# A drain instruction as the carrier of TensorE's semaphore increments in a vision transformer with experts

**Profiler page.** How to read it: one execution, slowest core, us unless ns; L and a number is a source line. 1 busy time by engine, 2 the same in 40 slices (tenths; PEclk the granted TensorE clock), 3 DMA queues, 4 the chain that set the end, 5 groups by cost and what they waited for, 6 DMA issues and landing times.

```text
span 926.9 us, 13753 instructions
## 1 busy us (share of the span) xinstructions
PE 630.3 (68%) x3844; PEld 530.4 (57%) x3844; DVE 434.6 (47%) x1077; ACT 335.3 (36%) x657; POOL 511.9 (55%) x540
## 2 busy tenths in 40 slices
PE   5175756778787878787878697869786766766300
PEld 3054345567666766676667666766675765655200
DVE  3824613654555455655564555455555642232201
ACT  1112112334433443454435343534353443443211
POOL 1500174047104775677567756775677667777374
PEclk9657757789977998799879987998799787777655
DMA  4980032144314332543254425431543152434211
GB/s 90 237 306 0 29 99 77 41 116 123 81 52 126 111 98 65 146 126 98 67 144 125 100 66 146 126 97 43 146 127 96 45 148 88 112 94 116 45 26 40
DMA packets 168355, 93.16 MB, mean 101 GB/s; under 512 B 99168, under 2 KB 152416, under 8 KB 168288
## 3 DMA queue, kind: packets, MB, share of 16 engines
q1 hardware_dynamic: 151904, 67.10, 27.4%
q0 software_dynamic: 16384, 25.20, 10.4%
HBM read 45.06 MB, written 47.19 MB: 100 GB/s over the span
## 4 chain that ended last, share of the span: by engine, by line
PE 45%; DVE 19%; POOL 16%; issue 11%; ACT 6%; DMA 2%; SPq 0%; POOLq 0%; ACTq 0%; DVEq 0%
POOL sums L421 9%; PE h_ps L1021 9%; PE y_ps L1036 7%; POOL rows_scratch L407 6%; PE wide_ps L894 6%; PE side_ps L961 3%; PE wide_ps L987 3%; PE turn_ps L1007 2%; PE hidT_ps L1029 2%; DVE twice L836 2%; PE wide_ps L998 2%; PE wide_ps L900 2%; PE wide_ps L968 2%; PE side_ps L932 2%; ACT tanh L512 1%
## 5 line engine op out<-in xcount | busy, mean ns | idle before, releaser
L407 POOL DMA_INDIRECT rows_scratch<-z_parts,place x256 | 247.1, 965 | 260.4 <-DVE place L823 160.4
L421 POOL DMA_INDIRECT sums<-y_scratch,place x256 | 246.9, 964 | 117.5 <-issue 74.4
L836 DVE SCALAR_TENSOR_TENSOR twice<-tanh,h_ps 128x512 f32<-128x512 f32 x96 | 65.8, 686 | 245.1 <-ACT tanh L512 245.1
L1021 PE MATMUL h_ps<-w_hi,rowsT 128*128 x384 | 124.0, 347 | 39.5 <-issue 33.2
L1036 PEld LDWEIGHTS y_ps<-w_sb,hidT 128*128 128x128 f32 x768 | 114.6, 225 | 33.4 <-issue 32.8
L1036 PE MATMUL y_ps<-w_sb,hidT 128*128 x768 | 118.1, 306 | 18.3 <-ACT hidT L518 18.3
L1021 PE MATMUL h_ps<-w_lo,rowsT 128*128 x384 | 113.6, 318 | 0.0
L1021 PEld LDWEIGHTS h_ps<-w_hi,rowsT 128*128 128x128 f32 x384 | 86.5, 225 | 45.7 <-issue 45.1
L505 ACT ACTIVATE rowsT<-turn_ps 128x512 fp32r<-128x512 f32 x96 | 57.5, 599 | 103.0 <-PE turn_ps L1007 102.0
L512 ACT ACTIVATE tanh<-h_ps 128x512 f32<-128x512 f32 x96 | 57.3, 597 | 93.9 <-PE h_ps L1021 93.8
L1021 PEld LDWEIGHTS h_ps<-w_lo,rowsT 128*128 128x128 f32 x384 | 87.1, 227 | 0.1
(11 more groups left out here) (171 smaller groups left out, 912.8 us busy)
## 6 DMA issues: line engine op xcount, KB each, us to landing
rows<-rows_scratch SPq DMA_DIRECT2D x96, 256.0 KB
y_scratch<-y SPq DMA_DIRECT2D x96, 128.0 KB
rows_scratch<-tanh SPq DMA_DIRECT2D x3, 3072.0 KB, 18.4
x_in<-in_x SPq DMA_DIRECT2D x32, 128.0 KB
xi_scratch<-xi SPq DMA_DIRECT2D x16, 256.0 KB, 3.3
hx<-xi_scratch SPq DMA_DIRECT2D x16, 256.0 KB
rows_scratch<-z_parts,place POOLq DMA_INDIRECT x256
sums<-y_scratch,place POOLq DMA_INDIRECT x256
```

The lines of the kernel that those rows point to most:

```text
L407: gp.indirect_dma_start(rows_dram[n], bass.IndirectOffsetOnAxis(ap=place[m % RING][:, r, j:j + 1], axis=0), z_parts[m % 2][:, j // 2, j % ...
L421: gp.indirect_dma_start(y_of[r][:, j // 2, j % 2, :], None, y_dram[m % 3], bass.IndirectOffsetOnAxis(ap=place[m % RING][:, r, j:j + 1], ax ...
L836: ve.scalar_tensor_tensor(twice[:, :, :], tanh[:, :, :], 1.0, halves[:, :, 0, :], ALU.add, ALU.mult).then_inc(S["twice_done"], 1)
L1021: mm = te.matmul(h_ps[:, j * 256:(j + 1) * 256], rowsT[g % 2][:, j * P:(j + 1) * P], w[:, bass.ds(e, 1), :, :].rearrange("d a n h -> d (a ...
```

**Starting point.**

| | before |
|---|---|
| median of three | 927.89 us |
| the profiled execution's own time | 928.65 us |
| its span in the trace | 926.9 us |
| mean granted clock of TensorE | 0.819 |
| PE busy | 630.3 us, 68% |
| PEld busy | 530.4 us, 57% |
| POOL busy | 511.9 us, 55% |
| DVE busy | 434.6 us, 47% |
| ACT busy | 335.3 us, 36% |
| chain that ended last | PE 45%, DVE 19%, POOL 16%, issue 11%, ACT 6%, DMA 2% |

**Reference program.**

```python
emb = einsum('bnk,ek->bne', patches, W) + b + pos_embed
xi  = layernorm(h).reshape(n, c, N)
K, Q, V = Wk@xi + bk, Wq@xi + bq, Wv@xi + bv      # 64 channels, 8 heads
Kh = softmax(K, over tokens); Qh = softmax(Q, over the head's channels)
ctx = einsum('nhks,nhvs->nhkv', Kh, Vh)
h  = h + transpose(Wr @ einsum('nhkv,nhks->nhvs', ctx, Qh) + br + xi)
p  = softmax(layernorm(h) @ gate_w + gate_b); the two best experts, renormalised
h  = h + sum over both of p_e * ((silu(x @ w1[e]) * (x @ w2[e])) @ w3[e])
```

**Change tried.** Every `then_inc` that stood on a matmul now stands on a drain instruction of TensorE, issued right behind that matmul. It is so for all stages: setup, embedding, attention, routing and experts. The matmuls, their order, the waits and the semaphore counts stay as they are.

```diff
...
                     for b in range(2):
                         te.matmul(wide_ps[:, b * 512:(b + 1) * 512], ident[:, :], pos_in[:, :, :].rearrange("p t e -> p (t e)"),
-                                  start=False, stop=True).then_inc(S["emb_ps_ready"], 1)
+                                  start=False, stop=True)
+                        te.drain().then_inc(S["emb_ps_ready"], 1)
...
                 for j in range(GROUP):
-                    mm = te.transpose(turn_ps[:, j * P:(j + 1) * P], rows[g % 3][:, j, :, :].rearrange("p n e -> p (n e)"), ident[:, :])
-                mm.then_inc(S["rowsT_ps_ready"], 1)
+                    te.transpose(turn_ps[:, j * P:(j + 1) * P], rows[g % 3][:, j, :, :].rearrange("p n e -> p (n e)"), ident[:, :])
+                te.drain().then_inc(S["rowsT_ps_ready"], 1)
...
                 for j, e in enumerate(experts[g]):
                     for w, first in ((w_hi, True), (w_lo, False)):
-                        mm = te.matmul(h_ps[:, j * 256:(j + 1) * 256], rowsT[g % 2][:, j * P:(j + 1) * P],
+                        te.matmul(h_ps[:, j * 256:(j + 1) * 256], rowsT[g % 2][:, j * P:(j + 1) * P],
                                        w[:, bass.ds(e, 1), :, :].rearrange("d a n h -> d (a n h)"), start=first, stop=not first)
-                mm.then_inc(S["h_done"], 1)
+                te.drain().then_inc(S["h_done"], 1)
...
                 for j in range(GROUP):
-                    mm = te.transpose(hidT_ps[:, j * P:(j + 1) * P], hid[g % 2][:, j, :], ident[:, :])
-                mm.then_inc(S["hidT_ps_ready"], 1)
+                    te.transpose(hidT_ps[:, j * P:(j + 1) * P], hid[g % 2][:, j, :], ident[:, :])
+                te.drain().then_inc(S["hidT_ps_ready"], 1)
...
                 for j, e in enumerate(experts.pop(g)):
-                    mm = te.matmul(y_ps[:, j * E:(j + 1) * E], hidT[g % 2][:, j * P:(j + 1) * P],
+                    te.matmul(y_ps[:, j * E:(j + 1) * E], hidT[g % 2][:, j * P:(j + 1) * P],
                                    w3_sb[:, bass.ds(e, 1), :].rearrange("h a d -> h (a d)"), start=True, stop=True)
-                mm.then_inc(S["y_done"], 1)
+                te.drain().then_inc(S["y_done"], 1)
...
```

More of the change, by code:

```diff
@@ L873, in setup_first @@
                 for j in range(PATCH):
-                    mm = te.matmul(side_ps[:, j * E:(j + 1) * E], tok_spread[:, j, :], ident[0:E, 0:E], start=True, stop=True)
-                mm.then_inc(S["tok_turned"], 1)
+                    te.matmul(side_ps[:, j * E:(j + 1) * E], tok_spread[:, j, :], ident[0:E, 0:E], start=True, stop=True)
+                te.drain().then_inc(S["tok_turned"], 1)
             def setup_rest():
@@ L880, in setup_rest @@
                 for n in range(4):
-                    mm = te.transpose(side_ps[:, n * E:(n + 1) * E], proj_in[:, n, :, :].rearrange("o d c -> o (d c)"),
+                    te.transpose(side_ps[:, n * E:(n + 1) * E], proj_in[:, n, :, :].rearrange("o d c -> o (d c)"),
                                       ident[0:E, 0:E])
-                mm.then_inc(S["proj_turned"], 1)
+                te.drain().then_inc(S["proj_turned"], 1)
             def embed(m, k, half_step):
@@ L910, in attend_early @@
                     for t in range(BLOCKS):
-                        mm = te.matmul(side_ps[:, 0:P], vals[:, t, :], kT[:, t, :], start=(t == 0), stop=(t == BLOCKS - 1))
-                    mm.then_inc(S["ctx_ps_ready"], 1)
+                        te.matmul(side_ps[:, 0:P], vals[:, t, :], kT[:, t, :], start=(t == 0), stop=(t == BLOCKS - 1))
+                    te.drain().then_inc(S["ctx_ps_ready"], 1)
                 if k == QTURN:
@@ L915, in attend_early @@
                     for t in range(BLOCKS):
-                        mm = te.transpose(wide_ps[:, t * P:(t + 1) * P], qs[:, t, :], ident[:, :])
-                    mm.then_inc(S["qT_ps_ready"], 1)
+                        te.transpose(wide_ps[:, t * P:(t + 1) * P], qs[:, t, :], ident[:, :])
+                    te.drain().then_inc(S["qT_ps_ready"], 1)
                 if k == ATTEND:
@@ L926, in attend_early @@
                             te.matmul(o[:, cols], hx[:, t * P:(t + 1) * P], turn_cols[:, :, :].rearrange("p b e -> p (b e)"), start=True, stop=False)
-                            mm = te.matmul(o[:, cols], qsT[:, t * P:(t + 1) * P], mix[:, :], start=False, stop=True)
-                        mm.then_inc(S["att_ps_ready"], 1)
+                            te.matmul(o[:, cols], qsT[:, t * P:(t + 1) * P], mix[:, :], start=False, stop=True)
+                        te.drain().then_inc(S["att_ps_ready"], 1)
                 if k == LOGITS:
@@ L931, in attend_early @@
                     for t in range(BLOCKS):
-                        mm = te.matmul(side_ps[:, t * 2 * EXPERTS:(t + 1) * 2 * EXPERTS], zT[:, t * P:(t + 1) * P],
+                        te.matmul(side_ps[:, t * 2 * EXPERTS:(t + 1) * 2 * EXPERTS], zT[:, t * P:(t + 1) * P],
                                        gate_cols[:, :, :].rearrange("p b e -> p (b e)"), start=True, stop=True)
-                    mm.then_inc(S["logits_ps_ready"], 1)
+                    te.drain().then_inc(S["logits_ps_ready"], 1)
                 if k == RANK:
@@ L939, in attend_early @@
                     for j in range(COLS - 1):
-                        mm = te.matmul(side_ps[:, (j + 1) * EXPERTS:256], ones_b[:, :],
+                        te.matmul(side_ps[:, (j + 1) * EXPERTS:256], ones_b[:, :],
                                        hot_b[:, j, :].unsqueeze(1).broadcast_to([P, COLS - 1 - j, EXPERTS]), start=False, stop=False)
-                    mm.then_inc(S["rank_ps_ready"], 1)
+                    te.drain().then_inc(S["rank_ps_ready"], 1)
                 if k == BASE:
@@ L945, in attend_early @@
                     te.matmul(side_ps[:, 0:256], tiles_all[:, :], earlier[:, :, :].rearrange("q j e -> q (j e)"), start=False, stop=True)
-                    te.matmul(side_ps[0:EXPERTS, 257:258], upto[:, :], tiles[:, :], start=True, stop=True).then_inc(S["base_ps_ready"], 1)
+                    te.matmul(side_ps[0:EXPERTS, 257:258], upto[:, :], tiles[:, :], start=True, stop=True)
+                    te.drain().then_inc(S["base_ps_ready"], 1)
                 if k == OWNER:
@@ L949, in attend_early @@
                     wait(pe, "ranked", 2 * m + 2)
-                    te.matmul(side_ps[0:1, 258:258 + TILES], ones[0:EXPERTS, 0:1], past[:, :], start=True, stop=True).then_inc(S["owner_ps_ready"], 1)
+                    te.matmul(side_ps[0:1, 258:258 + TILES], ones[0:EXPERTS, 0:1], past[:, :], start=True, stop=True)
+                    te.drain().then_inc(S["owner_ps_ready"], 1)
             def attend_late(m, k):
@@ L960, in attend_late @@
                     for j in range(PATCH):
-                        mm = te.matmul(side_ps[:, 0:COLS], x_cols[:, j, :], w_mean[:, j, :, :].rearrange("p t b -> p (t b)"),
+                        te.matmul(side_ps[:, 0:COLS], x_cols[:, j, :], w_mean[:, j, :, :].rearrange("p t b -> p (t b)"),
                                        start=(j == 0), stop=(j == PATCH - 1))
-                    mm.then_inc(S["mean_ps_ready"], 1)
+                    te.drain().then_inc(S["mean_ps_ready"], 1)
                 if k == KEYS:
@@ L967, in attend_late @@
                     for u in range(2):
-                        mm = te.matmul(wide_ps[:, u * 512:(u + 1) * 512], proj_k[:, :], hx[:, u * 512:(u + 1) * 512],
+                        te.matmul(wide_ps[:, u * 512:(u + 1) * 512], proj_k[:, :], hx[:, u * 512:(u + 1) * 512],
                                        start=True, stop=True)
-                    mm.then_inc(S["k_ps_ready"], 1)
+                    te.drain().then_inc(S["k_ps_ready"], 1)
                 if k == KTURN:
@@ L973, in attend_late @@
                     for t in range(BLOCKS):
-                        mm = te.transpose(wide_ps[:, t * P:(t + 1) * P], kexp[:, t * P:(t + 1) * P], ident[:, :])
-                    mm.then_inc(S["kT_ps_ready"], 1)
+                        te.transpose(wide_ps[:, t * P:(t + 1) * P], kexp[:, t * P:(t + 1) * P], ident[:, :])
+                    te.drain().then_inc(S["kT_ps_ready"], 1)
                 if k in (QUERIES, VALUES):
@@ L986, in attend_late @@
                             t = 2 * r + i
-                            mm = te.matmul(o[:, i * 256:(i + 1) * 256], hx[:, t * P:(t + 1) * P],
+                            te.matmul(o[:, i * 256:(i + 1) * 256], hx[:, t * P:(t + 1) * P],
                                            proj_qv[:, :, :].rearrange("p n c -> p (n c)"), start=False, stop=(i == 1))
-                        mm.then_inc(S["qv_ps_ready"], 1)
+                        te.drain().then_inc(S["qv_ps_ready"], 1)
                 if k == CONTEXT:
@@ L992, in attend_late @@
                     te.matmul(side_ps[:, P:P + 2 * MIXW], ctxT[:, :], wr_cols[:, :, :].rearrange("p b e -> p (b e)"),
-                              start=True, stop=True).then_inc(S["mix_ps_ready"], 1)
```

(6 more changed lines are left out.)

**After the run.** Run time went up by 47.6%.

The changed kernel took 1371.61 us (median of ten, 1364.81 to 1376.68) against 927.94 us before: a ratio of 1.476, 95% interval 1.473 to 1.480, or 444 us more. That is 0.81 us for each of the 546 drains. The profiled execution has a span of 1365.2 us and a mean granted clock of 0.636, against 0.819 before.

What follows compares the result with a forecast made beforehand. The prediction took PE to bound the middle of the kernel. It summed 928 us before, 58 us for stage crossings and 10 us for register loads to about 996 us, range 940 to 1050 us.

Steps and rivals of the forecast that it cites:

- The clock, forecast at nothing: Whole kernel: the lower clock between 1.2 and 2.4 GHz could be granted for longer if gaps grow, which only adds; no time given.
- The register loads, forecast at 10 us: Ahead of project_in: if the drain holds back PE's sequencer, 64 more groups pay for four register loads; a sixth counted, 10 us.
- The full price of 66 us: Ahead of project_in: 64 groups not paying today, times 1.03 us of issue each, before counting only a sixth.
- The restart of the array, forecast at 58 us: Where PE went straight on between stages: lost overlap and weight load come into the open, 96 x 2 x 0.3 = 58 us.
- The 0.3 us for a stage boundary: Between adjacent PE stages: overlap of 0.16 us plus up to 0.156 us of weight load exposed, together about 0.3 us.
- two crossings per group: Stage boundaries on the chain of waits, such as y_ps straight into h_ps: two per group taken as likely, in 96 groups.
- The way to a time that is not slower: On the chain: a cheap drain, 0.05 us, finds slack in idle PE time, about 932 us; chance of within 1% 0.13.

**Why the prediction was wrong.**

The direction was right and the size was not: about 996 us was predicted, at most 1050 us, and 1371.61 us was measured. The main cause of the 444 us is that a drain stops TensorE's sequencer until the array is empty, so that the sequencer can no longer run ahead; the gaps this opens cost time themselves and, together, bring the granted clock from 0.819 to 0.636. After the change the sequencer starts to read the expert numbers at 609.5 us, when the last matmul and the drain behind it have ended at 609.4 us; before, it read them 2.4 us ahead of their use. Three costs follow from it, in order of size.

**The clock, forecast at nothing.** The prediction mentioned that a lower clock would only add, and priced it at zero. This is the step that failed most. With four unneeded matmuls per group in the idle gap ahead of the h_ps matmuls of project_in, the changed kernel took 1191.74 us in place of 1371.61, at a clock of 0.851 in place of 0.636. So the lower clock was worth about 180 us, net of what the filler itself costs; the way from y_ps to h_ps was no shorter with it (198 against 182 us over all groups). In the kernel without drains the same filler cost 40 us, so it is no gain by itself. The rows to price it from were at hand before the change: the granted clock of the kernel before, in tenths of full speed for 40 slices, dips to 0.7 again and again in the middle, and its timeline has the four transposes of turn_hidden at either level, 0.60 us at 404.84 us (granted clock 1.00) and 1.05 us here (0.51):

```profile
PEclk9657757789977998799879987998799787777655
```

```profile
392.30 1.05 PE L1029 MATMUL hidT_ps<-ident,hid 128*128 128x128 f32 x4
```

In the timeline of before 72 groups have these transposes near the fast length and 18 near the slow one; after the change it is 2 and 90.

**The register loads, forecast at 10 us.** The mechanism was named: the drain might hold the sequencer, and then all groups would pay for reading four expert numbers. It was discounted to a sixth of 66 us, because the loads were taken to be hidden elsewhere or to run ahead of the drain. They don't: the idle time ahead of h_ps with nothing to wait for rose from 33.2 us to 181.9 us, in all 96 groups, by 149 us. The full price of 66 us was too low as well, as it charged 1.03 us to 64 groups; 1.03 us was what was left of a load that had partly run under matmuls (it started at 421.4 us, and the y_ps matmuls ended at 422.15 us), and the whole stop is 1.9 us in every group. With the drain behind project_out alone taken back the kernel took 1231.43 us (140 us less). With all drains kept and only the loads moved ahead of that drain it took 1243.80 us (128 us less). With that drain as the only one it took 1102.25 us (173 us more than before, the clock at 0.753).

**The restart of the array, forecast at 58 us.** The 0.3 us for a stage boundary was about right where it was seen: a single drain behind turn_hidden opens 0.39 us between two stages. The count was too low: two crossings per group were taken as lying on the chain, and with the drains the chain is 84% TensorE's weight loads, sequencer and issue, so more of the boundaries lie on it. That single drain took 17.2 us for 96, or 0.18 us each. As an estimate from this, the 546 drains of the change make 98 us (70 to 134 us by the interval of that run); no run measured the drains of the attention steps by themselves.

**The account.** 98 us of restarts, 149 us of exposed loads, and the rest of the 444 us, 197 us, for the clock; the filled gap gave 180 us of it. The first two are read at two different clocks and parts of them overlap (the drain at the loads also has its restart), so the split is an estimate, good to a few tens of microseconds. The kernel with the filler checks it: at a clock of 0.851 it was still 264 us slower than the kernel before; its way to h_ps was 165 us longer (198 against 33), which leaves 99 us for the restarts. Both kinds of gap lower the clock, and their effects do not add: it is 0.753 with the drain at the loads alone, 0.654 with all but that one (which leaves 64 us of idle time ahead of h_ps), 0.636 with all. It is not the number of drains that counts: 96 behind turn_hidden left the clock at 0.81, 96 behind project_out brought it to 0.753. And closing the gap is not what brings the clock back: with the loads moved ahead of the drain it was 0.660, with the gap filled by matmuls 0.851.

**The way to a time that is not slower**, a cheap drain that finds slack in the 32% of the span in which PE is idle, did not come. Some slack was used: PE's wait for VectorE's owner result ahead of the side_ps matmuls fell from 32.6 us to 5.7 us, and that for hidT ahead of y_ps from 18.3 us to 1.6 us. That is 44 us; all of PE's waits for other engines and for DMA together fell by 85 us (210 to 125), against several hundred that were added.

**What was not the cause.** A later signal. With the increments left on the matmuls and bare drains behind them the kernel took 1366.59 us, the same as the change within 0.4%.

**What to carry to other kernels.**

With its semaphore increment on the last matmul a stage left no gap here (turn started 0.16 us before the four transposes of turn_hidden ended), while a drain behind it costs by its place: 0.18 us at a plain boundary, 1.5 to 1.8 us where register reads follow. So put such reads ahead of the point at which the queue runs empty, between the last matmul and the drain if a drain must be there. When a change opens gaps in a TensorE stream whose granted clock is already below 1, price the matmuls at both levels of the clock and not only the gaps; here that was the largest term. A quick test for it is to fill the gap with matmuls that nobody reads, and to see whether the rest runs faster; put the same filler into the kernel without the gaps as well, where it cost 40 us here.

**What was not expected of the hardware.**

- Adding 384 bf16 matmuls of 128x512 made a kernel 13% faster (1371.61 to 1191.74 us), without shortening the way from one of its stages to the next.
- The granted clock fell although PE was busy for as large a share of the span as before (67% against 68%): the stages themselves, stretched at the lower clock, hold the share up. Busy share alone did not tell the clock in these runs: it was 73% at 0.654 with the drain behind project_out taken back, and 65% at 0.753 with that drain alone.
- The drain shows as a row of the sequencer, and its length is the time until the array is empty, not a price of its own. One behind the four transposes of turn_hidden lasted 1.087 us, from the time that they were issued:

```profile
L1034 PEldq DRAIN  x1: 1087/1087/1087, 603.6 to 603.6; - x1
```

The transposes started at 603.55 us and took 1.08 us, so nearly all of that row is their own time. Summing the drain rows would have overstated the cost.
